# A one-core ViT tower kernel: attention's value product is turned round, and the front's work is reordered with shorter chains

## The chip, the cores and the metric

One Trainium2 chip, one of its cores. The metric is the device time of one execution in microseconds (us). The kernel before has a median of 241.06 us over three runs.

## The reference

576 tokens of width 192 (64 images of 9 patches; a patch has 4096 numbers) pass through one block:

```
y = layernorm(patches) @ W_proj + b ; h = layernorm(y)            # front
q = cos(layernorm(h)[:, :96]) * cos(theta)                        # 12 heads of 8, q = k = v
h = h + softmax(q q^T / sqrt(8), per image and head) q @ W_comb^T # attention
x = layernorm(h); top 2 of 8 experts by x @ router^T
h = h + sum over the 2: w * (silu(x Wg^T) * (x Wu^T)) Wd^T         # experts, hidden width 768
```

## The kernel before, in words

**Tiles and groups.** The tokens stand in 5 tiles of 117 (13 images), handled in three groups: tiles 0 and 1, tiles 2 and 3, tile 4. PSUM bank g belongs to group g. All order is written by hand: each engine has one list of work, the engines meet by semaphores, and SyncE (SP) issues all plain loads in its own written order.

**Embedding.** `embed(t)` on TensorE multiplies tile t (32 slices of 128) with `gw`, the projection scaled by the first norm's gain. For tile 0 `gw` is made slice group by slice group: groups 0 and 1 by VectorE (`gains`), groups 2 to 7 by ScalarE (`scaled`), which squares a part of the tile between them. `squares` on ScalarE and `square_adds` (GpSimd for tiles 0, 2, 4, VectorE for 1 and 3) make the sum of squares; `square_sum(t)` on TensorE closes it. The two input buffers alternate: `load_x(t)` waits until tile t-2 has been embedded and squared.

**Weights of the experts.** 17 MB come as 64 pieces of 264 KB through 7 staging buffers. A piece is loaded (SP), its high half is cast by ScalarE (`high_parts`, L697), its rest is taken by GpSimd or VectorE (`rests`, L413). Piece n may be loaded only once piece n-7 is split. GpSimd takes pieces 0 to 41 here, VectorE the others, two ahead of the expert loop and one in each of its first 20 steps.

**Front of a group.** `front(g)` on VectorE waits for the embedding and the sum of squares of the whole group (L1059 is its first instruction), applies the norms (`spreads`, `rsqrt`, all small ops in a dependent chain), scales to angles, reduces them to a turn (`reduce_angle`, four ops, L954 to L957), waits for ScalarE's cosine (L702 absolute value, L704 sine), multiplies by cos(theta) (L1083), copies q to `qx` (L1084) and writes two layouts of 16-bit high and low parts of q, `qab`: three ops of VectorE (L1088, L1089, L1091) and one copy of ScalarE (L713).

**Attention of a tile.** TensorE transposes `qab` (`turn_queries`), ScalarE copies it (`turned`, L717); `scores` are 4 mask matmuls (L1258) and 12 products (L1260) in four row strips of 32; ScalarE takes the exponential (`attend`, L726) into `probs`, fp32. `weigh` (L1271) then multiplies per head with the probabilities as stationary operand and 9 moving columns (8 values and a column of ones, which gives the softmax's denominator). `weighed(g)` on VectorE takes the reciprocal of the denominators (L1044) and multiplies (L1045). The result has tokens in the partitions, so `turn_outputs` transposes it on TensorE and `outputs` copies it on ScalarE (L736) before `project`.

**After it.** `normed(g)` adds and norms (L1098 is its first instruction), `turn_normed`, `rows` and `route` give the router's logits, `choose(g)` the top two (L1110 is its first instruction). Then come ranks and the expert loop: 16 chunks of 3 steps, whose first matmul is L1413. VectorE's order after the embedding is

```python
front(0); square_adds(3); front(1); weighed(0); front(2); weighed(1)
normed(0); normed(1); weighed(2); choose(0); normed(2); choose(1); choose(2)
```

Of the kernel before, what the change touches and what calls it, by code (L numbers as in the profile page):

```python
# [7 lines left out]
def vit_tower(nc, x, ln1_g, ln1_b, w_proj, b_proj, ln2_g, ln2_b, theta, w_comb, router,  # L8
# [37 lines left out]
    DX = DK + 1  # L46
# [17 lines left out]
    MAGIC = 1.5 * 2.0 ** 23  # L64
    TWO_PI_A = 6.28125
# [9 lines left out]
    POOL_PIECES = 42  # L75
    VEC_GAINS = 2
# [18 lines left out]
    with ctx:  # L95
# [68 lines left out]
        wcomb = sb("wcomb", [Q, D])  # L164
# [14 lines left out]
        qx = sb("qx", [P, TILES, HEADS, DX])  # L179

        QAB = TILES * 2 * HEADS * 4 * DK // 2
# [3 lines left out]
        qab = shared[:, 0:QAB].bitcast(f16).rearrange("p (s t h r d) -> p s t h r d", t=TILES, s=2, h=HEADS, r=4)  # L185
# [20 lines left out]
        rden = sb("rden", [P, 3, HEADS])  # L206
        o = sb("o", [P, 3, Q])
        oT = sb("oT", [Q, 3, TOK])
# [119 lines left out]
        side_ready = sem("side_ready")  # L328
# [6 lines left out]
        o_ready = sem("o_ready")  # L335
        oT_done = sem("oT_done")
# [82 lines left out]
        def _(sp):  # L419
# [44 lines left out]
            load_pieces(5, 12)  # L464
            load_x(3)
            load_x(4)

# [4 lines left out]
            load_pieces(12, 16)  # L472
# [3 lines left out]
            load_pieces(16, 44)  # L476
# [21 lines left out]
        def _(pool):  # L498
# [13 lines left out]
            g.memset(qx[:, :, :, :], 1.0)  # L512
# [37 lines left out]

            square_adds(0)
# [10 lines left out]
            rests(14, 34)  # L562
            low_parts(0)
            rests(34, 37)
            low_parts(1)
            rests(37, 39)
            low_parts(2)
            rests(39, POOL_PIECES)
# [94 lines left out]
        def _(sc):  # L663
# [35 lines left out]
            def cosine(n, dst, src):  # L699

                sc.wait_ge(angle_ready, n + 1)
                a.activation(src, src, ACT.Abs).then_inc(abs_done, 1)  # L702
                sc.wait_ge(abs_done, n + 1)
                a.activation(dst, src, ACT.Sin, bias=halfpi[0:TOK, 0:1], scale=-1.0).then_inc(cos_ready, 1)  # L704

            def cosine_of(gr):

                t0, t1 = GROUPS[gr]
                n = t1 - t0
                cosine(gr + 1, in_group(gr, n * Q, n * Q, TOK), in_group(gr, 0, n * Q, TOK))  # L710
                sc.wait_ge(q_ready, gr + 1)
                high = qab[0:TOK, 1, t0:t1].rearrange("p t h r d -> p (t h) r d")[:, :, 0:2, :]
                a.copy(high, spread(qx[0:TOK, t0:t1, :, 0:DK].rearrange("p t h d -> p (t h) d").rearrange("p h (o d) -> p h o d", o=1), 2, 2)).then_inc(side_ready, 1)  # L713
# [15 lines left out]

            def outputs(g):  # L730
                t0, t1 = GROUPS[g]
                n = t1 - t0
                sc.wait_ge(oT_done, g + 1)
                if g:
                    sc.wait_ge(proj_done, g)
                a.copy(oT[:, 0:n, :], in_group(g, 0, n * TOK, Q).rearrange("p (t c) -> p t c", t=n)).then_inc(oT_ready, 1)  # L736
# [42 lines left out]
            squares(1, 0, 3)  # L779
            for j in range(3, NG):  # L780
                squares(1, j, j + 1)
                high_parts(j - 3, j - 2)
            cosine(0, ctheta[0:TOK, :], ps[0:TOK, 4 * BANK:4 * BANK + Q])
            for j in range(NG):
                squares(2, j, j + 1)
                if j < 7:
                    high_parts(5 + j, 6 + j)
# [4 lines left out]
            high_parts(13, 14)  # L792
            squares(3, 5, 7)
            high_parts(14, 15)
            squares(3, 7, NG)
            squares(4, 0, 2)
            table(1, ACT.Exp)
            high_parts(15, 16)
            squares(4, 2, 3)
            high_parts(16, 17)  # L800
# [5 lines left out]
            high_parts(17, 18)  # L806
# [3 lines left out]
            high_parts(18, 19)  # L810
            squares(4, 7, NG)
            table(2, ACT.Sin)
            high_parts(19, 20)
            cosine_of(1)
            table(3, ACT.Exp)
            high_parts(20, 21)
            turned(2)
            high_parts(21, 22)
            attend(2)
            turned(3)  # L820
            outputs(0)
            high_parts(22, 24)
            attend(3)
            table(4, ACT.Sin)
            high_parts(24, 27)
            cosine_of(2)
            table(5, ACT.Exp)
            high_parts(27, 29)
            turned(4)
            high_parts(29, 30)  # L830
            attend(4)
            outputs(1)
            high_parts(30, 34)
            rows(0)
            high_parts(34, 36)
            both_choices(0)
            outputs(2)
            high_parts(36, 38)
            rows(1)
            high_parts(38, 40)  # L840
            rows(2)
            high_parts(40, 42)
# [3 lines left out]
            high_parts(42, 43)  # L846
# [33 lines left out]
            high_parts(43, 45)  # L880
            high = 45
            for n in range(NSTEP):
                c, r = divmod(n, STEPS)
                silu(n)
                if n >= 1:
                    hidden_high(n - 1)
                if r == 1 and c + 1 < CHUNKS:
                    rows_high(c + 1)
                if r == 2 and c:
                    finish(c - 1)  # L890
                if high < NP * E:
                    high_parts(high, high + 1)
                    high += 1
                if n == 2:
                    both_choices(2)
# [4 lines left out]
        def _(dve):  # L900
# [13 lines left out]
            def rsqrt(g, vv):  # L914
# [6 lines left out]
                for less, more in RSQRT_STEPS:  # L921
                    link(v.tensor_tensor(w, at, vv, ALU.mult))
                    link(v.scalar_tensor_tensor(w, w, -less, at, ALU.mult, ALU.mult))
                    link(v.scalar_tensor_tensor(y, w, more, at, ALU.add, ALU.mult))
                    at = y

            def spreads(g, src):
# [13 lines left out]
                rsqrt(g, vv)  # L941

            def normalize(g, dst, src):

                spreads(g, src)
# [47 lines left out]
            gains(1)  # L993
# [13 lines left out]
            for j in range(NW):  # L1007
                if j >= VEC_GAINS:
                    dve.wait_ge(w_in[j], 16)
                bias_sum(j)  # L1010
# [23 lines left out]
            def weighed(g):  # L1034
# [4 lines left out]
                if g:  # L1039

                    dve.wait_ge(oT_done, g)
                pv = in_group(g, 0, n * HEADS * DX, TOK).rearrange("p (h d) -> p h d", d=DX)
                rd = rden[0:TOK, 0:n, :].rearrange("p t h -> p (t h)")
                link(v.reciprocal(rd, pv[:, :, DK]))  # L1044
                v.tensor_tensor(o[0:TOK, 0:n, :].rearrange("p t (h d) -> p (t h) d", d=DK), pv[:, :, 0:DK],  # L1045
                                spread(rd.rearrange("p (h o) -> p h o", o=1), 2, DK), ALU.mult).then_inc(o_ready, 1)

            def front(g):
# [30 lines left out]
                link(normalize(g, lambda t: angles[:, (t - t0) * Q:(t - t0 + 1) * Q], lambda t: h0[0:TOK, t, :]))  # L1079
                reduce_angle((turned, angles), turns[0:TOK, 0:n * Q])  # L1080
# [3 lines left out]
                v.tensor_copy(qx[0:TOK, t0:t1, :, 0:DK], q.rearrange("p t (h d) -> p t h d", d=DK)).then_inc(q_ready, 1)  # L1084

                qs = spread(angles.rearrange("p (h o d) -> p h o d", o=1, d=DK), 2, 2)
                one, two = (qab[0:TOK, side, t0:t1].rearrange("p t h r d -> p (t h) r d") for side in range(2))
                link(v.tensor_copy(one[:, :, 0:4:2, :], qs))  # L1088
# [425 lines left out]
```

## Time and profile before

| | |
|---|---|
| median of 3 runs | 241.06 us (237.69 to 242.51) |
| the profiled execution | 241.39 us; span of its instructions 239.5 us |
| busy | PE 85%, PEld 69%, DVE 59%, ACT 57%, POOL 56% |
| mean granted TensorE clock | 0.871 of full |
| moved by DMA | 36.29 MB |

A busy share is a mean over stages with different limits: about 131 us pass before the first matmul of the expert loop, and about 108 us after it. Shares are read stage by stage.

### The profile page before, as it was taken

The numbers are of one execution on the slowest core, as the hardware profiler recorded it, in microseconds if no ns is written. First come the engines' busy times: TensorE is split into PE (matmuls) and PEld (weight loads), VectorE is DVE, ScalarE is ACT, GpSimd is POOL, SyncE is SP. The second block draws the span as 40 slices with busy tenths as digits, with TensorE's granted clock in tenths as the row PEclk, the third lists the DMA queues.
The fourth block names the chain that finished last, engine by engine and source line by source line (L and its number), as shares of the span: only waits on it lengthen the run. The fifth ranks groups of instructions, "written<-read, shape, count | busy, mean of one in ns | idle before, by whom it ended". The sixth has DMA issues, their size and how long they took to land.

```text
span 239.5 us, 4604 instructions
## 1 busy us (share of the span) xinstructions
PE 203.6 (85%) x1419; PEld 166.4 (69%) x1433; DVE 142.2 (59%) x490; ACT 137.2 (57%) x322; POOL 133.6 (56%) x186
## 2 busy tenths in 40 slices
PE   0898999898099996988874999999999999999960
PEld 0796999897089986968663577667667677766740
DVE  1993468970568548647377577777765544554430
ACT  0797479720876849754665676765564444444430
POOL 7166186993353797657488885675522233332222
PEclk9999999999659887555555599999999999999996
DMA  5999999299910066654367444776341112222221
GB/s 167 352 361 321 350 401 425 85 303 256 284 62 4 0 172 190 159 159 129 104 200 230 140 113 115 189 180 161 58 106 16 19 19 38 38 41 41 20 30 16
DMA packets 20384, 36.29 MB, mean 151 GB/s; under 512 B 3817, under 2 KB 10249, under 8 KB 19977
## 3 DMA queue, kind: packets, MB, share of 16 engines
q1 hardware_dynamic: 17417, 33.24, 44.7%
q0 software_dynamic: 2944, 2.76, 8.0%
q8 instruction: 12, 0.20, 0.4%
q14 instruction: 11, 0.09, 0.1%
HBM read 31.63 MB, written 4.36 MB: 150 GB/s over the span
## 4 chain that ended last, share of the span: by engine, by line
PE 64%; DMA 13%; ACT 10%; issue 5%; DVE 3%; POOL 1%; SPq 1%; POOLq 1%; ACTq 0%; DVEq 0%
PE ps L1225 11%; PE ps L1271 8%; DMA experts<-x_t 7%; DMA stage<-w_exp 5%; PE ps L1415 5%; PE ps L1425 4%; PE ps L1413 4%; PE ps L1418 4%; PE ps L1417 4%; ACT experts L767 4%; PE ps L1382 3%; PE ps L1414 3%; PE ps L1439 3%; PE ps L1441 3%; PE ps L1440 3%
## 5 line engine op out<-in xcount | busy, mean ns | idle before, releaser
L1225 PE MATMUL ps<-experts 128*117 128x193 f32 (+1 forms) x320 | 62.1, 355 | 8.0 <-DVE experts L962 6.1
L1225 PEld LDWEIGHTS ps<-experts 128*117 128x117 f32 (+1 forms) x320 | 57.9, 198 | 10.1 <-DMA experts<-x_t 7.5
L413 POOL TENSOR_TENSOR experts<-stage,experts 128x528 bf16<-128x528 f32 x42 | 49.0, 1195 | 19.0 <-ACT experts L697 19.0
L697 ACT CAST experts<-stage 128x528 f16<-128x528 f32 x64 | 39.1, 630 | 12.8 <-DMA stage<-w_exp 12.8
L1166 DVE TENSOR_TENSOR shared<-shared,ps 128x256 f32<-128x256 f32 x48 | 20.2, 421 | 38.2 <-ACT shared L852 35.6
L852 ACT ACTIVATE shared<-ps 128x256 f32<-128x256 f32 x48 | 18.5, 385 | 32.0 <-PE ps L1418 31.8
L643 POOL DMA_INDIRECT out<-shared x8 | 12.4, 1545 | 29.7 <-ACT shared L877 27.0
L534 POOL TENSOR_TENSOR experts<-experts 128x468 f32<-128x468 f32 x14 | 16.5, 1177 | 17.9 <-ACT experts L681 17.7
L643 POOL DMA_INDIRECT out<-shared,slot_row x8 | 13.0, 1625 | 21.9 <-ACT shared L877 21.9
L1439 PE MATMUL ps<-experts,shared 128*128 128x192 f16 (+1 forms) x96 | 23.6, 246 | 1.6 <-DVE shared L1171 1.6
L681 ACT ACTIVATE experts<-experts 128x468 f32<-128x468 f32 x39 | 22.4, 588 | 3.4 <-DMA experts<-x_t 1.8
L1440 PE MATMUL ps<-experts,shared 128*128 128x192 bf16 (+1 forms) x96 | 23.6, 246 | 0.0
L1441 PE MATMUL ps<-experts,shared 128*128 128x192 f16 (+1 forms) x96 | 23.6, 246 | 0.0
L1425 PEld LDWEIGHTS ps<-ident,shared 128*128 128x128 f32 x96 | 13.1, 143 | 11.9 <-issue 2.9
L1171 DVE TENSOR_TENSOR shared<-ps,shared 128x256 bf16<-128x256 f32 x48 | 20.1, 418 | 1.8 <-ACT shared L856 1.5
L1425 PE MATMUL ps<-ident,shared 128*128 128x128 f32 x96 | 19.0, 279 | 1.2 <-issue 0.8
L1415 PE MATMUL ps<-experts,shared 128*128 128x512 f16 (+1 forms) x48 | 18.7, 389 | 0.9 <-issue 0.2
L1413 PE MATMUL ps<-experts,shared 128*128 128x512 f16 (+1 forms) x48 | 18.7, 389 | 0.7 <-ACT shared L863 0.7
L1417 PE MATMUL ps<-experts,shared 128*128 128x512 f16 (+1 forms) x48 | 18.7, 390 | 0.0
L1418 PE MATMUL ps<-experts,shared 128*128 128x512 bf16 (+1 forms) x48 | 18.7, 390 | 0.0
L856 ACT CAST shared<-ps 128x256 f16<-128x256 f32 x48 | 17.7, 368 | 1.7 <-PE ps L1425 1.6
L413 DVE TENSOR_TENSOR experts<-stage,experts 128x528 bf16<-128x528 f32 x22 | 15.5, 703 | 1.0 <-ACT experts L697 1.0
(234 smaller groups left out, 385.7 us busy)
## 6 DMA issues: line engine op xcount, KB each, us to landing
stage<-w_exp SPq DMA_DIRECT2D x64, 264.0 KB
experts<-x_t SPq DMA_DIRECT2D x3, 1888.0 KB, 9.8
experts<-w_proj SPq DMA_DIRECT2D x8, 384.0 KB, 6.7
experts<-x_t SPq DMA_DIRECT2D x8, 236.0 KB, 6.9
experts<-x_t SPq DMA_DIRECT2D x2, 944.0 KB, 6.2
slot_x<-experts SPq DMA_DIRECT2D x1, 1032.0 KB, 12.5
shared<-slot_x SPq DMA_DIRECT2D x8, 129.0 KB, 2.2
out<-h SPq DMA_DIRECT2D x1, 351.0 KB
```

The costliest lines, as they stand in the source:

```text
L413: ops.tensor_tensor(lo_w[:, to + EW:to + EW + PW], stage[:, n % STAGES, :], hi_w[:, to:to + PW], ALU.subtract).then_inc(split_pool if on_p ...
L643: pool.indirect_dma_start(out=out, out_offset=bass.IndirectOffsetOnAxis(ap=rows, axis=0), in_=yc[:, c % YB, :], in_offset=None, compute_op ...
L697: a.copy(hi_w[:, to:to + PW], stage[:, n % STAGES, :]).then_inc(hi_done, 1)
L1225: last = mm(dst, xbuf[:, t % 2, k, 0:m], gw[:, k, :], start=k == 0, stop=k == KT - 1)
L1413: mm(dst, x1h[:, c % 2, 0, :], part_w(0, off, k1, 2 * BLK), start=True, stop=False)
L1415: mm(dst, x1l[:, c % 2, :], part_w(0, off, k1, 2 * BLK), start=False, stop=False)
L1417: mm(dst, x1h[:, c % 2, 1, :], part_w(0, off, k2, 2 * BLK), start=False, stop=False)
L1418: mm(dst, x1h[:, c % 2, 1, :], part_w(1, off, k2, 2 * BLK), start=False, stop=True).then_inc(gu_done, 1)
L1425: last = tr(pcol(4 + n % 2, h * P, P), hid[:, n % 2, h * P:(h + 1) * P], ident[:, :])
L1439: mm(y, hh[:, n % 2, h, :], part_w(0, off, col, D), start=k == 0, stop=False)
L1440: mm(y, hh[:, n % 2, h, :], part_w(1, off, col, D), start=False, stop=False)
L1441: last = mm(y, hl[:, n % 2, h, :], part_w(0, off, col, D), start=False, stop=end)
```

## The change: what it does

- **Loads.** Tile 3 is loaded after piece 8 (before: after piece 11), tile 4 after piece 11; pieces 12 to 15 now stand ahead of the blank rows that SP writes to memory, not behind them.
- **gw.** Groups alternate: even ones by VectorE, odd ones by ScalarE; ScalarE squares half of tile 0 between them and the rest after it. GpSimd starts its sums only after VectorE's four groups.
- **ScalarE's order.** The cosine of group 0 and the squares of tile 3 come ahead of piece 10's cast and those after it. ScalarE has cast 41 pieces ahead of the loop, not 45; GpSimd splits 38, not 42; the first four steps of the loop take two pieces each, not one.
- **Angles.** `normalize` scales by 1/(2 pi) at once; two ops replace the four of `reduce_angle`, and ScalarE's absolute value goes.
- **q.** VectorE writes one high and one low copy (`qhl`), and a copy into `qv`, where each head has 32 columns, zero but for its 8 values. ScalarE makes both layouts of `qab` out of `qhl`, three copies.
- **weigh.** Per head, `qv` (32 columns) is the stationary operand and the probabilities stream (117 columns). Head (a, b) writes partitions 32b to 32b+31; three heads add up into one strip. Twelve more matmuls with columns of ones (`den_sum`) give the denominators, spread in the same layout. The output comes transposed, so `turn_outputs` and `outputs` go; `weighed` takes the reciprocal of, and multiplies, 128 x 234 elements of a two-tile group.

```diff
             load_x(2)
-            load_pieces(5, 12)
+            load_pieces(5, 9)
             load_x(3)
+            load_pieces(9, 12)
             load_x(4)
+            load_pieces(12, 16)
...
-            load_pieces(12, 16)
+            load_pieces(16, 20)
...
+            pool.wait_ge(gw_ready, NW // 2)
             square_adds(0)
...
+                a.activation(in_group(gr, n * Q, n * Q, TOK), in_group(gr, 0, n * Q, TOK), ACT.Sin,
+                             bias=halfpi[0:TOK, 0:1], scale=-FULL_TURN).then_inc(cos_ready, 1)
+                sc.wait_ge(halves_ready, gr + 1)
...
+                a.copy(one.rearrange("p h (o l) d -> p h o (l d)", o=2),
+                       spread(both.rearrange("p h (o l) d -> p h o (l d)", o=1), 2, 2))
+                for l in range(2):
+                    last = a.copy(two[:, :, 2 * l:2 * l + 2, :], spread(both[:, :, l:l + 1, :], 2, 2))
...
-            squares(0, 0, 2)
-            for j in range(VEC_GAINS, NW):
+            for j in range(1, NW, 2):
                 scaled(j)
-                squares(0, j, j + 1)
+                squares(0, j // 2, j // 2 + 1)
             sc.wait_ge(tok_done, 1)
             a.copy(c1_row, ps[ONE_Q:TOKX, emb_at(0):emb_at(0) + D]).then_inc(c1_ready, 1)
...
-            squares(3, 0, 3)
+            squares(3, 0, 2)
+            high_parts(9, 10)
+            squares(3, 2, 3)
             cosine_of(0)
-            high_parts(12, 13)
-            squares(3, 3, 5)
...
+            squares(3, 3, NG)
+            high_parts(10, 13)
             squares(4, 0, 2)
             table(1, ACT.Exp)
...
+                w = n * TOK
+                link(v.reciprocal(rden[:, 0:w], in_group(g, w, w, P)))
+                v.tensor_tensor(oT[:, 0:w], in_group(g, 0, w, P), rden[:, 0:w], ALU.mult).then_inc(oT_ready, 1)
...
+                whole = turns[0:TOK, 0:n * Q]
+                link(v.tensor_scalar(whole, angles, 0.25, MAGIC, ALU.add, ALU.add))
+                v.scalar_tensor_tensor(angles, whole, MAGIC, angles, ALU.subtract, ALU.subtract).then_inc(angle_ready, 1)
...
+                link(v.tensor_copy(high, qs))
+                v.tensor_tensor(low, qs, high, ALU.subtract).then_inc(halves_ready, 1)
...
-                for h in range(HEADS):
-                    a, b = divmod(h, HB)
-                    c = g * BANK + (i * HEADS + h) * DX
-                    last = mm(ps[0:TOK, c:c + DX], probs(t)[0:TOK, b, a, :], qx[0:TOK, t, h, :], start=True, stop=True)
+                w = (GROUPS[g][1] - GROUPS[g][0]) * TOK
+                for den in (0, 1):
+                    for h in range(HEADS):
+                        a, b = divmod(h, HB)
+                        at = a * HB * GROUP + b * GROUP
+                        c = g * BANK + den * w + i * TOK
+                        who = den_sum[0:TOK, a, :] if den else qv[0:TOK, t % SLOTS, at:at + GROUP]
+                        last = mm(ps[b * GROUP:(b + 1) * GROUP, c:c + TOK], who, probs(t)[0:TOK, b, a, :],
+                                  start=a == 0, stop=a == HA - 1)
```

## Rows read from the trace of the kernel before

**Rows 1.** Windows by stage: window, length, busy us (instructions) per engine, PEclk, DMA share, GB/s.

```profile
58.80:65.90 7.10, 0.00 (x0) 0.00 (x0) 3.26 (x5) 5.03 (x10) 2.38 (x2) 0.71 1.01 287
65.90:72.00 6.10, 6.09 (x42) 5.48 (x43) 3.78 (x17) 4.50 (x9) 3.52 (x3) 0.50 0.15 60
93.00:131.20 38.20, 30.58 (x174) 27.35 (x175) 24.45 (x121) 24.04 (x53) 27.07 (x30) 0.50 0.56 160
131.20:239.50 108.30, 98.26 (x771) 68.27 (x785) 60.36 (x163) 55.08 (x159) 48.42 (x64) 0.96 0.36 76
```

**Rows 2.** Chain of work that ended last, its longest transfer: start, us, what.

```profile
48.70 12.11 DMA stage<-w_exp
```

**Rows 3.** Timeline of SP's issues from tile 2's load on: start, us, what.

```profile
25.43 0.52 SPq L425 DMA_DIRECT2D experts<-x_t  x1
...
35.19 12.01 SPq L425 DMA_DIRECT2D experts<-x_t  x2
47.25 0.43 SPq L470 DMA_DIRECT2D slot_x<-experts  x1
...
48.70 5.46 SPq L438 DMA_DIRECT2D stage<-w_exp  x4
```

**Rows 4.** Issue to landing of the loads of tiles 2 to 4 (line 425).

```profile
DMA to landing us min/median/max: 8.2/9.8/10.6
```

**Rows 5.** Timeline of ScalarE: the copy of q's layout, then the stall.

```profile
50.30 0.51 ACT L713 CAST shared<-qx 117x384 f16<-117x384 f32 x1 [0.82 <-DVE qx L1084]
60.83 0.63 ACT L697 CAST experts<-stage 128x528 f16<-128x528 f32 x1 [10.02 <-DMA stage<-w_exp]
```

**Rows 6.** Timeline of TensorE: tiles 2 and 3 embedded, then scores, weigh, a sum.

```profile
36.08 10.76 PE L1225 MATMUL ps<-experts 128*117 128x193 f32 x64 [0.20 <-DMA experts<-x_t]
...
48.01 10.74 PE L1225 MATMUL ps<-experts 128*117 128x193 f32 x64
65.91 1.73 PE L1236 MATMUL ps<-share,experts 128*117 128x1 f32 x8 [7.16 <-DVE experts L1021]
...
76.59 0.40 PE L1258 MATMUL ps<-mask 32*117 32x351 f16 x4
...
77.08 2.23 PE L1225 MATMUL ps<-experts 128*117 128x193 f32 x12
79.15 2.53 PE L1271 MATMUL ps<-qx,yy 117*117 117x9 f32 x24
...
93.68 4.89 PE L1271 MATMUL ps<-qx,shared 117*117 117x9 f32 x24
```

**Rows 7.** Timeline of VectorE from front(1) to choose(0) and normed(2).

```profile
67.77 0.16 DVE L1059 COPY small<-ps 117x2 f32<-117x2 f32 x1 [1.92 <-PE ps L1236]
...
78.91 0.37 DVE L954 TENSOR_SCALAR ps<-ps 117x192 f32<-117x192 f32 x1
...
82.80 0.37 DVE L1083 TENSOR_TENSOR ps<-ps,ctheta 117x192 f32<-117x192 f32 x1 [2.35 <-ACT ps L704]
83.48 0.55 DVE L1088 CAST shared<-ps 117x384 f16<-117x384 f32 x1
89.11 0.16 DVE L1059 COPY small<-ps 117x1 f32<-117x1 f32 x1 [3.42 <-PE ps L1236]
97.83 0.27 DVE L954 TENSOR_SCALAR ps<-ps 117x96 f32<-117x96 f32 x1
104.60 0.31 DVE L1044 RECIPROCAL rden<-ps 117x24 f32<-117x24 f32 x1 [3.49 <-PE ps L1271]
110.28 0.55 DVE L1098 TENSOR_TENSOR h<-h,ps 117x384 f32<-117x384 f32 x1 [1.16 <-PE ps L1285]
114.82 0.23 DVE L1044 RECIPROCAL rden<-ps 117x12 f32<-117x12 f32 x1 [0.62 <-PE ps L1271]
118.45 0.17 DVE L1110 COPY logit<-ps 117x16 f32<-117x16 f32 x1 [3.11 <-PE ps L1301]
120.15 0.35 DVE L1098 TENSOR_TENSOR h<-h,ps 117x192 f32<-117x192 f32 x1
```

More of the change, by code:

```diff
@@ L511, in _ @@
             g.memset(ones_b[:, :], 1.0)
-            g.memset(qx[:, :, :, :], 1.0)
+            g.memset(qv[:, :, :], 0.0)
+            link(g.memset(den_sum[:, :, :], 0.0))
+            for a in range(HA):
+                g.memset(den_sum[:, a, a * DK:(a + 1) * DK], 1.0)
+            g.memset(den_sum[:, 0, HA * DK:GROUP], 1.0)
             g.memset(cum[:, :, :], 0.0)
@@ L709, in cosine_of @@
                 n = t1 - t0
[L710 to L713, printed above, removed]
+                sc.wait_ge(angle_ready, gr + 2)
+                a.activation(in_group(gr, n * Q, n * Q, TOK), in_group(gr, 0, n * Q, TOK), ACT.Sin,
+                             bias=halfpi[0:TOK, 0:1], scale=-FULL_TURN).then_inc(cos_ready, 1)
+                sc.wait_ge(halves_ready, gr + 1)
+                both = qhl[0:TOK, 0:n].rearrange("p t h l d -> p (t h) l d")
+                one, two = (qab[0:TOK, side, t0 % SLOTS:t0 % SLOTS + n].rearrange("p t h r d -> p (t h) r d") for side in range(2))
+                a.copy(one.rearrange("p h (o l) d -> p h o (l d)", o=2),
+                       spread(both.rearrange("p h (o l) d -> p h o (l d)", o=1), 2, 2))
+                for l in range(2):
+                    last = a.copy(two[:, :, 2 * l:2 * l + 2, :], spread(both[:, :, l:l + 1, :], 2, 2))
+                last.then_inc(qab_ready, n)
             def turned(t):
@@ L879, in _ @@
             rows_high(0)
-            high_parts(43, 45)
-            high = 45
+            high_parts(39, 41)
+            high = 41
             for n in range(NSTEP):
@@ L890, in _ @@
                     finish(c - 1)
-                if high < NP * E:
-                    high_parts(high, high + 1)
-                    high += 1
+                for _ in range(2 if n < 4 else 1):
+                    if high < NP * E:
+                        high_parts(high, high + 1)
+                        high += 1
                 if n == 2:
@@ L1006, in _ @@
             dve.wait_ge(bias_in, 16)
-            for j in range(NW):
-                if j >= VEC_GAINS:
-                    dve.wait_ge(w_in[j], 16)
+            gains(4)
+            bias_sum(0)
+            gains(6)
+            for j in range(1, NW):
+                dve.wait_ge(w_in[j], 16)
                 bias_sum(j)
@@ L1202, in _ @@
                     slot_facts(c - 1)
-                if rest < NP * E:
-                    rests(rest, rest + 1)
-                    rest += 1
+                for _ in range(2 if n < 4 else 1):
+                    if rest < NP * E:
+                        rests(rest, rest + 1)
+                        rest += 1
             hidden_low(NSTEP - 1)
@@ L1284, in project @@
                 for i in range(t1 - t0):
[L1285 removed]
+                    last = mm(in_group(g, i * 256, D, TOK), oT[:, i * TOK:(i + 1) * TOK], wcomb[:, :], start=True, stop=True)
                 last.then_inc(proj_done, 1)
```

174 lines of the change are left out of this document (73 added, 101 removed).

## The prediction

> **What bounds the kernel now.** I read the windows by stage first. After 131.2 us the expert loop keeps TensorE busy 98.3 of 108.3 us, and the change leaves that work alone; so the question is the 131 us ahead of it. There two things show [rows 1]: 7.1 us (58.8 to 65.9) in which TensorE does nothing while the DMA engines are full, and a long stretch from 93 us on with no engine full and TensorE's clock granted at 0.50, its 1.2 GHz level.
>
> The chain of waits names the hole: a transfer of a weight piece, 12.11 us [rows 2]. SP's timeline says why: tile 3's load is issued at 35.19 and tile 4's just before the blank rows go out at 47.25; pieces 12 to 15 follow at 48.70, behind both [rows 3]. ScalarE's list wants piece 12 ahead of the last squares of tile 3, so it stands still for 10.02 us, to 60.83 [rows 5]. TensorE has finished tile 3 at 48.01 + 10.74 = 58.75 and waits 7.16 us for the sum of squares [rows 6]; VectorE's `front(1)` starts at 67.77 [rows 7].
>
> From there VectorE's list is the path: it is one dependent chain, and its idle stretches are waits for others: 2.35 (cosine), 3.42 (tile 4's embedding), 3.49 (`weigh`), 1.16 (`project`) and 3.11 us (the router) [rows 7].
>
> **The change, part by part.**
>
> *Tile 0's gains (nothing).* Splitting the groups over two engines ends tile 0 and 1 earlier, but tile 2's matmuls start when their load lands (0.20 us of wait, 36.08) [rows 6]. That load is issued at 25.43 after the same five pieces as before [rows 3] and lands no sooner than 8.2 us later [rows 4], at 33.6. So the gain is between 0 and 2.5 us; I take 0. The work moved to VectorE lies beside the wait for this load; without that cover it would cost little more than the gain.
>
> *The hole.* Piece 12 is no longer ahead of tile 3's squares, which wait only for tile 3 (issued by 35.19, landed within 10.6 us, so by 45.8 [rows 3, 4]) and for `front(0)`. So the eight matmuls of the sum follow tile 3 at 58.75; they took 1.73 us at half the clock [rows 6], 0.87 at full. `front(1)` starts at 59.7 instead of 67.77: 8.1 us. Tile 4's load, issued at 46.9, the same condition as before, lands by 57.5 at the latest [rows 4]; what is late next is piece 12 behind it, which ScalarE now wants before the squares of tile 4 and before the first `turned`, about 60: 2 us or so of slack. TensorE no longer stops, so I expect embedding and attention to 78 us at the 2.4 GHz level; before, the clock fell to 0.50 right after the hole [rows 1].
>
> *front(1).* 67.77 to 78.91 (11.14 us) stays [rows 7]. Two of four ops of 0.37 to 0.40 remain: +0.8, 71.6. ScalarE's cosine: before, 2.35 us of wait, held up by its table load and casts; these stay, the absolute value goes. Between 0.5 and 2.35, I take 1.5: 73.1. Then four ops on 192 columns (product, high, low, `qv`), 0.37 each: 74.6. The three ops of 384 columns, about 0.55 [rows 7], are gone. ScalarE gets three copies (768 and twice 384 columns, the latter 0.51 [rows 5]; together about 1.7 us) for one copy and the absolute value; they end at 76, before TensorE wants them.
>
> *weighed(0).* The reciprocal grows from 24 to 234 columns. 24 cost 0.31, 12 cost 0.23 [rows 7]: 6.7 ns a column, so 0.31 + 210 x 0.0067 = 1.7 us, plus 0.4 for the product: 76.7. This is VectorE time that the change adds, 1.4 us a group; in exchange two transposes, a copy on ScalarE and their hops leave the path.
>
> *weigh.* Nothing in this trace shows matmuls into column strips. One record of 193 columns takes 10.74 / 64 = 0.168 us, 0.87 ns a column [rows 6], so a record of 117 takes 0.102. There are 24 products of two records each: 4.9 us a tile if they run one after another, twice the 2.4 of before (2.53, and 4.89 at half the clock [rows 6]). The lower bound is the row strips of `scores`: 16 matmuls between 76.59 and 77.08 [rows 6], 0.031 us each, so 48 x 0.031 = 1.5 us. Consecutive products go to different strips, but the two records of one product share a strip and must follow each other; then two strips overlap at a time: 2.45 us. I take that, no change of length.
>
> The Trainium skill, "TensorE: Matmul & The Clock Gate", Part 3 (packing small matmuls), measures 2.38 times for three column strips; by it the estimate is 4.9 / 2.38 = 2.1 us. The same section says a weight load runs beside a matmul only when it is for other rows, which speaks against the change, since all 32-column loads here use the same rows. In the expert loop, where every product uses all rows, matmuls and loads are busy 98.3 + 68.3 us in 108.3 us [rows 1], so loads do lie beside matmuls of the same rows.
>
> *front(2).* It waits for tile 4's sum. On TensorE, from 59.7: tile 4's 10.75, two scores and two turns 1.7, two `weigh` 4.9, waits for ScalarE's copies and exponentials about 0.8, the sum 0.5: 78.3. So VectorE waits 1.6. Then 8.72 us (89.11 to 97.83 [rows 7]), two ops 0.6, cosine 0.5, four ops of 0.27: 89.2.
>
> *weighed(1)* needs `weigh(3)`: two `weigh` and a `project` after the scores of tile 3, with the clock perhaps falling in between. From no wait to 3.3 us; I take 0.5, then 2.1: 91.8. *normed(0), normed(1)*: from 110.28 to 114.20 (114.82 less its 0.62 of wait) is 3.92 each [rows 7]: 99.6. *weighed(2)*, 117 columns: 0.23 + 105 x 0.0067 + 0.3 = 1.2: 100.8. *choose(0)* waits for the router of group 0, which comes after `weigh(4)`: 0 to 2.6 (before 3.11), I take 1.2; its length is 120.15 - 118.45 = 1.7 [rows 7]: 103.7. From *normed(2)* to the loop nothing changes: 131.2 - 120.15 = 11.05 [rows 1, 7]. The loop starts at 114.8, 16.4 us earlier.
>
> *The loop.* Eight more casts and rests in its first four steps (four on ScalarE, four on VectorE, which takes over GpSimd's last four pieces): the first two steps run at half the clock and hide theirs; two may show, 0 to 1 us, I take 0.5. With 49 pieces cast after four steps the supply then stands as before.
>
> Sum: 239.5 - 16.4 + 0.5 = 223.6 us of span; the profiled execution lies 1.9 above its span: **225.5 us**. That execution (241.39) stands 0.3 above the median.
>
> **The rivals.**
>
> 1. *Column strips run freely, TensorE never on the path* (weigh 1.5): `front(2)` waits 0.2 instead of 1.6, the waits of `weighed(1)` and `choose(0)` go (1.7), the cosine comes 1 us earlier: 225.5 - 4.1 = 221.4. For it: the row strips. Against: the record pairs.
> 2. *One after another* (weigh 4.9): +4.9 before `front(2)`, about +3 before `weighed(1)`, +2 before `choose(0)`: 235.4.
> 3. *Weight loads stand in line with the matmuls*, as the skill's rule above would have it: a 117-column load takes at most 2.4 / 24 = 0.1 us [rows 6], so 32 columns 0.027, 48 of them 1.3 us per `weigh`: two before `front(2)`, one before `choose(0)`: 229.4. Against it: the busy times in rows 1.
> 4. *The hole moves*: ScalarE now stands before piece 12 or 13 ahead of `turned(0)`. If these land 5 us after they are due, 5 us return: 230.5. For it: DMA is full in that stretch [rows 1].
> 5. *The gain is given back in the loop*: its pieces are wanted 16 us earlier; if loads or splits pace it, up to all 16.4 return: 241. Against it: each expert's pieces stand split at least two steps ahead by the written order.
> 6. *Slower*: `weigh` streams one after another and the clock does not hold, so 9.8 us each, and tile 4 takes 21.5. From 59.7 that is 21.5 + 19.6 + 4 = 104.8 for the start of `front(2)` against 89.1 before [rows 7] (+15.7), less some 4 us of shorter chains: about 253. It decides when a `weigh` costs over (89.1 - 59.7 - 10.75 - 3) / 2 = 7.8 us, so only at half the clock.
>
> **The numbers.** Forecast 0.43, rivals 1 to 6: 0.20, 0.12, 0.06, 0.10, 0.05, 0.04. Within 2% (236.2 to 245.9, about what a measurement tells from no change) lie rival 5 and a part of rival 2: 0.09; slower 0.05; faster 0.86. The range runs from rival 1 with the first gain of 2.5 us in it, 219, to rival 2, 235; rivals 5 and 6 and the tails are left out.
>
> **What would show it.** Right: no idle time of TensorE over 2 us between 36 and 78; `front(1)` near 59.7 and `front(2)` near 78; reciprocals of 1.7 us; a `weigh` of about 2.45 us at full clock; the loop's first matmul near 115. Wrong: a wait of ScalarE on a weight piece near 55 to 62, a `weigh` near 5 us, clock at 0.50 before 75, or a loop longer than 109 us.

## The result and the profile after

The changed kernel takes **223.72 us** (median of ten runs, 221.16 to 225.03) against 241.42 us for the kernel before, measured beside it: a ratio of 0.9295, 95% interval 0.923 to 0.9361. Forecast were 225.5 us with a range of 219 to 235. The profiled execution took 222.62 us, with a span of 220.7 and a mean granted clock of 0.921; its sum is set below against the forecast's 223.6 us of span.

The windows by stage of the changed kernel (window, length, busy us and instructions of PE, PEld, DVE, ACT, POOL, then PEclk, DMA share, GB/s) answer to [rows 1]:

```profile
58.80:65.90 7.10, 6.46 (x87) 5.85 (x89) 5.14 (x27) 6.26 (x11) 5.49 (x5) 1.00 1.03 235
65.90:72.00 6.10, 6.10 (x115) 5.44 (x106) 5.51 (x24) 5.88 (x11) 5.04 (x5) 1.00 0.16 33
72.00:78.00 6.00, 4.70 (x35) 4.53 (x33) 4.56 (x14) 4.75 (x10) 6.00 (x16) 1.00 0.35 96
115.00:220.70 105.70, 95.84 (x766) 66.97 (x777) 61.94 (x166) 53.97 (x159) 47.50 (x57) 0.97 0.38 84
```

The 7.1 us in which TensorE did nothing are gone, and its clock reads 1.00 (2.4 GHz) to 78 us, where it read 0.71 and then 0.50 before. All five engines now share that stretch: ScalarE is as busy as TensorE. The last row, most of the expert loop, is TensorE's as before: 95.8 of 105.7 us.

VectorE's timeline of the changed kernel (start, us, line, operation, tiles, and in brackets the idle time ahead of it and what ended that) answers to [rows 7]:

```profile
60.07 0.16 DVE L1060 COPY small<-ps 117x2 f32<-117x2 f32 x1 [3.81 <-PE ps L1239]
...
72.94 0.37 DVE L1087 TENSOR_TENSOR ps<-ps,ctheta 117x192 f32<-117x192 f32 x1 [0.97 <-ACT ps L711]
...
74.27 1.61 DVE L1046 RECIPROCAL yy<-ps 128x234 f32<-128x234 f32 x1
...
76.47 0.16 DVE L1060 COPY small<-ps 117x1 f32<-117x1 f32 x1 [0.16 <-PE ps L1239]
...
87.89 1.62 DVE L1046 RECIPROCAL yy<-ps 128x234 f32<-128x234 f32 x1
...
93.10 1.67 DVE L949 TENSOR_SCALAR xs<-h,mv,rs 117x192 f32<-117x192 f32 x2
...
97.93 0.67 DVE L949 TENSOR_SCALAR xs<-h,mv,rs 117x192 f32<-117x192 f32 x2
...
99.63 0.17 DVE L1114 COPY logit<-ps 117x16 f32<-117x16 f32 x1
```

`front(1)` starts at 60.07 instead of 67.77, `front(2)` at 76.47 instead of 89.11, `choose(0)` at 99.63 instead of 118.45. The brackets tell more than the starts: ahead of `front(2)`, the second reciprocal and `choose(0)`, where 3.42, 3.49 and 3.11 us were waited before, stand 0.16 us, nothing and nothing. Only the pair at 93.10, with which `normed(0)` writes `xs` for its two tiles, takes longer than its twin at 97.93.

TensorE's timeline of the changed kernel (same columns), with the first matmul of the expert loop, answers to [rows 6]:

```profile
29.07 0.57 PE L1239 MATMUL ps<-share,experts 128*117 128x1 f32 x4 [1.17 <-POOL experts L542]
...
36.60 1.71 PE L1228 MATMUL ps<-experts 128*117 128x193 f32 x9
...
65.20 0.81 PE L1278 MATMUL ps<-shared,qv 117*32 117x117 f32 x24
65.83 0.79 PE L1278 MATMUL ps<-shared,den_sum 117*32 117x117 f32 x24
66.55 0.40 PE L1261 MATMUL ps<-mask 32*117 32x351 f16 x4
...
78.51 0.40 PE L1261 MATMUL ps<-mask 32*117 32x351 f16 x4 [1.81 <-ACT qabT L724]
...
112.07 0.59 PE L1411 MATMUL ps<-experts,shared 128*128 128x512 f16 x1 [0.72 <-ACT shared L862]
```

A whole `weigh`, 48 records, runs from 65.20 to 66.55: 1.35 us. The loop begins at 112.07 (131.2 before) and lasts 108.6 us (108.3 before). So the whole gain lies ahead of the loop.

Medians are over all executions and ratios over the undisturbed ones; the profiled executions of e3 and e4 were disturbed, some per cent longer at a lower clock, and only single stretches are read from them.

### The profile page after: what moved, and what is told of

Same layout as the page of the kernel before. It is cut to its first block, busy times and chain, and to the rows that moved or that the text cites. A ratio compares the mean times of both kernels' runs of the same rounds, so it can differ in the third digit from the quotient of the medians.

```text
span 220.7 us, 4824 instructions
## 1 busy us (share of the span) xinstructions
PE 187.0 (85%) x1534; PEld 148.7 (67%) x1548; DVE 147.8 (67%) x487; ACT 135.8 (62%) x314; POOL 131.9 (60%) x187
## 4 chain that ended last, share of the span: by engine, by line
PE 46%; ACT 15%; DVE 14%; POOL 9%; issue 8%; DMA 5%; POOLq 1%; ACTq 0%; DVEq 0%
PE ps L1228 6%; PE ps L1413 5%; PE ps L1423 4%; PE ps L1411 4%; PE ps L1416 4%; PE ps L1415 4%; POOL h L540 4%; ACT experts L704 4%; DMA stage<-w_exp 4%; PE ps L1412 3%; PE ps L1380 3%; ACT L760 3%; PE ps L1437 3%; PE ps L1439 3%; PE ps L1438 3%
## 5 line engine op out<-in xcount | busy, mean ns | idle before, releaser
L1228 PE MATMUL ps<-experts 128*117 128x193 f32 (+1 forms) x320 | 58.7, 343 | 7.6 <-DVE experts L963 6.4
L1228 PEld LDWEIGHTS ps<-experts 128*117 128x117 f32 (+1 forms) x320 | 55.6, 191 | 8.9 <-DMA experts<-x_t 7.7
L413 POOL TENSOR_TENSOR experts<-stage,experts 128x528 bf16<-128x528 f32 x38 | 44.5, 1197 | 9.6 <-ACT experts L704 9.6
L851 ACT ACTIVATE shared<-ps 128x256 f32<-128x256 f32 x48 | 18.6, 387 | 31.3 <-PE ps L1416 30.4
L1437 PE MATMUL ps<-experts,shared 128*128 128x192 f16 (+1 forms) x96 | 23.7, 246 | 1.6 <-DVE shared L1175 1.6
L413 DVE TENSOR_TENSOR experts<-stage,experts 128x528 bf16<-128x528 f32 x26 | 18.2, 709 | 1.1 <-ACT experts L704 1.0
```

The source lines that it names most:

```text
L413: ops.tensor_tensor(lo_w[:, to + EW:to + EW + PW], stage[:, n % STAGES, :], hi_w[:, to:to + PW], ALU.subtract).then_inc(split_pool if on_p ...
L1228: last = mm(dst, xbuf[:, t % 2, k, 0:m], gw[:, k, :], start=k == 0, stop=k == KT - 1)
L1437: mm(y, hh[:, n % 2, h, :], part_w(0, off, col, D), start=k == 0, stop=False)
```

## The experiments

The start of `front(1)` moves by up to 2 us from run to run of code that is the same up to there (58.70 to 60.66 in the kernels below), by when the loads land and by whether the clock falls on the way. TensorE's timeline of e9, a repetition of the changed kernel, shows the latter in tile 1:

```profile
29.06 7.18 PE L1228 MATMUL ps<-experts 128*117 128x193 f32 x32
```

These matmuls take 5.51 us in the changed kernel's own execution. In e9 the clock reads 0.50 from 30 to 32 us, behind a stop of 1.16 us; the changed kernel has the same stop, 1.17 us, and its clock stays at 1.00. So beside each time stands, where it helps, the stretch from `front(1)`'s start to the loop's first matmul: 52.0 us in the changed kernel, 53.0 in e9.

**e1 and e2: each half alone.** e1 is the kernel before with the order of the loads, the alternating gains, ScalarE's list and GpSimd's share of the change; e2 is the changed kernel with those put back.

```diff
             load_x(2)
-            load_pieces(5, 12)
+            load_pieces(5, 9)
             load_x(3)
+            load_pieces(9, 12)
             load_x(4)
+            load_pieces(12, 16)
...
-            high_parts(12, 13)
-            squares(3, 3, 5)
+            squares(3, 3, NG)
+            high_parts(10, 13)
```

These are lines of e1 against the kernel before; e2 has the same ones turned round, against the changed kernel.

> The kernel before with only the changed order of the front (loads, gains, ScalarE's list, 38 pieces for GpSimd, two pieces in the first four steps); attention, angles and q layouts as before. Theory 1 (the hole in front of the sum of tile 3 and the clock that fell behind it are worth more than the new attention): VectorE's front(1) starts near 60 instead of 67.8, the clock holds to about 75, front(2) starts near 78 instead of 89.1: about 230.5 us. Rival A (the order carries nearly all, since the old weigh lay beside VectorE's chain): 225 or less. Rival B (the gain of the order is given back to the old attention's waits): 237 or more.

> The changed kernel with the order of the front put back as it was; attention, angles and q layouts as changed. Theory 1: the hole stands again (TensorE idle about 7 us to 66, front(1) near 67.8, clock at half behind it), later waits stay short: about 233 us, so that the two parts' gains add up to no more than the whole 17.7. Rival A: 239 or more. Rival B (attention carries most of it): 228 or less.

e1 took 236.89 us (ratio 0.9797, interval 0.9752 to 0.9843), e2 233.23 us (0.9624, 0.9574 to 0.9675). e2 came as expected. e1 did not: the hole went and `front(1)` came at 58.92, and yet the time is 6 us over what the sum gave. It came nearest to the rival in which the gain is given back. Windows of e1 (columns as above):

```profile
66.00:68.00 2.00, 2.00 (x30) 1.92 (x30) 1.86 (x10) 0.79 (x3) 1.92 (x2) 1.00 0.04 8
68.00:70.00 2.00, 2.00 (x10) 1.99 (x9) 1.76 (x9) 2.00 (x3) 0.38 (x2) 0.64 0.00 0
70.00:72.00 2.00, 2.00 (x10) 1.99 (x10) 1.46 (x5) 1.97 (x4) 1.92 (x2) 0.50 0.00 0
```

TensorE's timeline of e1:

```profile
64.67 2.53 PE L1274 MATMUL ps<-qx,shared 117*117 117x9 f32 x24
...
70.75 4.75 PE L1274 MATMUL ps<-qx,yy 117*117 117x9 f32 x24
75.34 7.17 PE L1228 MATMUL ps<-experts 128*117 128x193 f32 x32
```

VectorE's timeline of e1, the start of `front(2)`:

```profile
82.94 0.16 DVE L1063 COPY small<-ps 117x1 f32<-117x1 f32 x1 [6.18 <-PE ps L1239]
```

TensorE is busy for all 6 us of these windows, and its granted clock falls to 0.50 all the same. The second `weigh` then takes 4.75 us, tile 4's last matmuls run slowly, and VectorE waits 6.18 us for them: of the 8.9 us won at `front(1)`, 6.2 are left at `front(2)`. By the ratios the halves alone win 2.0% and 3.8%, together 7.1%: some 3 us belong to neither half (by the three intervals, an estimate of 1 to 5 us).

**e5: is it the old `weigh` that takes the clock?** e1 with one product in place of twelve:

```diff
-                for h in range(HEADS):
-                    a, b = divmod(h, HB)
-                    c = g * BANK + (i * HEADS + h) * DX
-                    last = mm(ps[0:TOK, c:c + DX], probs(t)[0:TOK, b, a, :], qx[0:TOK, t, h, :], start=True, stop=True)
+                c = g * BANK + i * HEADS * DX
+                last = mm(ps[0:TOK, c:c + HEADS * DX], probs(t)[0:TOK, 0, 0, :], qx[0:TOK, t, :, :], start=True, stop=True)
```

> The kernel with only the order changed (236.9 us), with the twelve short products of each weigh (24 records that move 9 columns each) replaced by one product that moves all 108 columns with the first head's probabilities; the other eleven heads' probabilities are left out. Theory 1 (the old short products pull the granted clock down although TensorE never rests there): the clock stays at 1.00 to past 76 us, front(2) starts at about 77 us instead of 82.9, and with the later weighs gone too the time is about 227 us. Rival (the 1.35 us stop of TensorE at 60.5 us, or something else in that stretch, takes the clock): it still reads 0.50 between 70 and 76 us, front(2) starts at 79 us or later, and the time is 231 us or more.

The other eleven heads' probabilities are left out, and a `weigh` is 2 records instead of 24. 226.35 us (0.9396, 0.9331 to 0.9461), as theory 1 had it. Windows of e5:

```profile
68.00:70.00 2.00, 1.99 (x13) 1.68 (x12) 1.69 (x13) 2.00 (x4) 1.71 (x2) 1.00 0.00 0
70.00:72.00 2.00, 2.00 (x14) 2.00 (x13) 1.86 (x6) 1.97 (x4) 1.84 (x3) 1.00 0.00 0
```

TensorE's timeline of e5, the stop and the sum of tile 4:

```profile
62.62 0.40 PE L1261 MATMUL ps<-mask 32*117 32x351 f16 x4 [1.34 <-ACT qabT L719]
...
74.20 0.47 PE L1239 MATMUL ps<-share,experts 128*117 128x1 f32 x4
```

The stop of 1.34 us is still there, as in e1 (1.35 us, at 60.48), and the clock stays at 1.00. So it was not the stop: with the short products gone, the clock holds. The kernel before shows too that no stop is needed. There TensorE has been busy since 65.91 us, the second `weigh` ends at 81.7 [rows 6], and the clock falls behind it (window of the kernel before, columns as above):

```profile
81.00:84.00 3.00, 3.00 (x17) 2.99 (x17) 1.17 (x3) 2.13 (x6) 2.92 (x13) 0.70 0.00 0
```

What in the short products does it, their few columns or their many weight loads, no run separates.

From tile 3's sum to tile 4's, TensorE needs 14.8 us here (59.45 to 74.20) and 23.7 in e1 (58.65 to 82.36). Of the 9.0 us, two `weigh` of 2.46 us against two of 0.37 are 4.2; the other 4.8 us are the clock. This is the likely source of what belongs to neither half, though no run prices it by itself: without the new `weigh`, the new order brings TensorE's work together only to run it at 1.2 GHz.

**e6: what is a `weigh` worth?** Every record twice:

```diff
-                for den in (0, 1):
+                for den in (0, 1, 0, 1):
```

> The changed kernel (223.7 us) with every record of weigh issued twice, so that a weigh takes 2.7 us at full clock, somewhat more than the 2.45 us of the forecast. Theory 1 (the forecast's sum is right in how a weigh reaches VectorE, and only its length was mis-sized): two weighs lie ahead of front(2), which had 0.16 us of wait, so it starts 2.5 us later, and the waits ahead of weighed(1) or choose(0) come back with 1 to 1.5 us: 227 to 228 us. Rival (VectorE and ScalarE set the pace, weigh lies beside them): at most 225 us, and front(2) within 1 us of 76.5.

225.99 us (0.9378, 0.9313 to 0.9443): about 2.3 us more, and from `front(1)` to the loop 55.1 instead of 52.0 to 53.0. By its time this lies midway between the two expectations; `front(2)`, at 80.41 instead of 76.47, is nearer to theory 1. VectorE's timeline of e6:

```profile
75.67 0.37 DVE L1087 TENSOR_TENSOR ps<-ps,ctheta 117x192 f32<-117x192 f32 x1 [3.12 <-ACT ps L711]
...
80.41 0.16 DVE L1060 COPY small<-ps 117x1 f32<-117x1 f32 x1 [1.37 <-PE ps L1239]
...
92.39 1.62 DVE L1046 RECIPROCAL yy<-ps 128x234 f32<-128x234 f32 x1 [1.30 <-PE ps L1278]
```

The waits that the forecast had put ahead of `front(2)` (1.6 us) and `weighed(1)` (0.5 us) are there as soon as a `weigh` takes what the forecast gave it or a little more. But the wait that grows most is a third one: 3.12 us for the cosine of group 1, 0.97 in the changed kernel. Of the 2.15 us between them, 1.2 come from `weigh`: on TensorE the first tile's stands ahead of the second tile's scores, and ScalarE waits for these (1.40 us, 0.19 in the changed kernel) and takes the cosine only after them. The other 0.9 are not `weigh`'s: in this execution ScalarE had waited 2.95 us for a weight piece, to 58.44, and the first tile's scores were late already. The clock stays at 1.00 from 64 to 80 us, so 2.7 us of this `weigh` do not take it down where 2.5 us of the old one did.

**e3: must products of one strip follow each other?** The heads taken strip by strip, three of a strip in a row:

```diff
-                        a, b = divmod(h, HB)
+                        b, a = divmod(h, HA)
```

> The changed kernel with weigh's 24 products in another order: the three heads of one column strip in a row, not one head per strip in turn. Same products, same sums. Theory 1 (products overlap because consecutive ones go to different strips; a record can't start ahead of one issued before it): 21 of 24 records of each half stand in line, 42 x 0.102 = 4.3 us a weigh at full clock instead of 1.35; front(2) starts about 5 us later, whole kernel about 231 to 234 us. Rival (strips are filled out of order from a queue, or the records are simply shorter than the serial estimate): weigh stays at 1.35 us and the kernel at 223.7.

224.27 us (0.9245, 0.9184 to 0.9306): the time does not move. TensorE's timeline of e3, the first records of a `weigh` and what follows the last:

```profile
65.70 1.18 PE L1278 MATMUL ps<-shared,qv 117*32 117x117 f32 x20
...
68.04 0.40 PE L1261 MATMUL ps<-mask 32*117 32x351 f16 x4
```

A `weigh` takes 2.34 us instead of 1.35, both at a clock of 1.00, from the order alone. The theory that a strip's products wait for each other in full would have needed over 4 us, the rival no change: both missed. Where the 1.0 us more per `weigh` goes is not shown. In e3's trace it arrives at VectorE, as waits of 2.43 us for the cosine, 1.14 ahead of `front(2)` and 1.84 ahead of the second reciprocal; yet the median stays, and the mean granted clock of the other executions of e3, 0.94, lies above the changed kernel's 0.91 to 0.93.

**e8: what is the reciprocal worth?** The three reciprocals become copies; the division is left out.

```diff
-                link(v.reciprocal(rden[:, 0:w], in_group(g, w, w, P)))
+                link(v.tensor_copy(rden[:, 0:w], in_group(g, w, w, P)))
```

> The changed kernel (223.7 us) with the three reciprocals replaced by copies of the same width (the sums are multiplied by the denominators; the division is left out). A copy of 234 columns should take about 0.4 us instead of 1.61. Theory 1 (ScalarE's and TensorE's chains stand right behind VectorE's): the 1.2 us of group 0 go into the wait ahead of front(2), those of group 1 mostly into a wait ahead of normed(1), and only about 1 us is saved: 222.5 to 223. Rival (the forecast's sum, in which each reciprocal lies on the path): 1.2 + 1.2 + 0.6 = 3 us are saved, 220.7.

222.08 us (0.9235, 0.9162 to 0.9308), 51.5 us from `front(1)` to the loop: 1.6 us saved by the medians, 0.5 by this stretch, nearer to theory 1 than to the rival. VectorE's timeline of e8:

```profile
72.80 0.39 DVE L1046 COPY yy<-ps 128x234 f32<-128x234 f32 x1
...
75.01 0.16 DVE L1060 COPY small<-ps 117x1 f32<-117x1 f32 x1 [1.38 <-PE ps L1239]
...
92.29 0.56 DVE L1102 TENSOR_TENSOR h<-h,ps 117x384 f32<-117x384 f32 x1 [0.43 <-PE ps L1286]
...
97.73 0.17 DVE L1114 COPY logit<-ps 117x16 f32<-117x16 f32 x1 [1.02 <-PE ps L1302]
```

The copy takes 1.22 us less, and some 3 us of VectorE's work go with the three. Three waits for TensorE come up in their place, 2.8 us together. So behind VectorE's list TensorE's, with ScalarE's copies between, stands close.

**e4: tile 0's squares earlier.** GpSimd does not wait for VectorE's gains, and ScalarE squares the rest of tile 0 ahead of its copy of the first row.

```diff
-            pool.wait_ge(gw_ready, NW // 2)
             square_adds(0)
...
+            squares(0, NW // 2, NW)
             sc.wait_ge(tok_done, 1)
             a.copy(c1_row, ps[ONE_Q:TOKX, emb_at(0):emb_at(0) + D]).then_inc(c1_ready, 1)
-            squares(0, NW // 2, NW)
```

> The changed kernel; GpSimd's sums of tile 0 no longer wait for VectorE's four gain groups, and ScalarE makes the last four squares of tile 0 before the copy that waits for the end of its embedding. Theory 1 (the new order of tile 0 made its sum late: TensorE stood 1.17 us in tile 1 for it and the load of tile 2 went out 0.9 us later): the stop goes, load at 25.4, tile 2 starts 0.5 to 1.2 us earlier and the whole is 222.5 to 223.2 us. Rival (GpSimd and VectorE get in each other's way, the gains take longer and the embedding of tile 0 ends later): 223.7 to 225.

223.41 us (0.922, 0.9171 to 0.9269): no difference. TensorE's stop in tile 1 is gone, and tile 2's load goes out at 25.06 instead of 26.31 (with the order unchanged, e6 to e10 have 25.26 to 26.27). But ScalarE's copy is now late, and the stop stands one step earlier, 2.13 us instead of 0.40 ahead of tile 1; its matmuls then take 7.18 us, as the clock reads 0.50 from 26 to 28 us (TensorE's timeline of e4):

```profile
24.08 7.18 PE L1227 MATMUL ps<-experts 128*117 128x193 f32 x32 [2.13 <-ACT h L776]
```

**e7: the cosine ahead of the casts.** ScalarE takes the sine as soon as its table is loaded; the casts (the pieces in the new second argument) fill its wait for the halves.

```diff
             table(2, ACT.Sin)
-            high_parts(17, 19)
-            cosine_of(1)
+            cosine_of(1, (17, 19))
...
-            high_parts(22, 25)
-            cosine_of(2)
+            high_parts(22, 23)
+            cosine_of(2, (23, 24))
             table(5, ACT.Exp)
+            high_parts(24, 25)
```

> The changed kernel (223.7 us) with ScalarE's cosine of groups 1 and 2 ahead of the weight casts that stood before it; the casts fill ScalarE's wait for the halves instead. Theory 1 (the casts hold the cosine, and VectorE's list is the path): the waits of 0.97 and 1.11 us ahead of the product with the cosine shrink to about 0.5 each, and the time falls by 0.8 to 1.2 us, to 222.5 to 222.9. Rival (TensorE's chain of turns, scores and weighs ends together with VectorE's): what VectorE wins it waits for later, and the time stays within 0.3 us of 223.7.

222.81 us (0.9168, 0.9077 to 0.9259): the median is theory 1's, but the interval overlaps the changed kernel's, and the trace shows nothing won ahead of the loop: 53.7 us from `front(1)` on. The two waits did shrink, to 0.46 and 0.38 us. What took the gain was neither theory's. VectorE's timeline of e7:

```profile
91.41 2.34 DVE L951 TENSOR_SCALAR xs<-h,mv,rs 117x192 f32<-117x192 f32 x2
...
96.90 1.28 DVE L951 TENSOR_SCALAR xs<-h,mv,rs 117x192 f32<-117x192 f32 x2
```

These are the pairs with which `normed` writes `xs`. They took 0.67 us each in the kernel before, 1.67 and 0.67 in the changed kernel; here they lose 2.3 us against 0.67 each, 1.3 us more than in the changed kernel. GpSimd was casting without a pause from 88.99 to 95.94, and busy again, with shorter operations, from 97.00.

**e9 to e11: GpSimd held back, and all together.** e9 is the changed kernel again, run beside the other two. e10 adds two waits to GpSimd's list; e11 has these (ahead of pieces 26 and 29), e7's order, and e4 with two squares moved instead of four.

```diff
-            rests(14, 30)
+            rests(14, 27)
+            pool.wait_ge(xn_ready, 1)
+            rests(27, 29)
+            pool.wait_ge(xn_ready, 2)
+            rests(29, 30)
```

> The changed kernel once more, as the measure for the two kernels beside it: 223.7 us, within half a per cent. Its pairs of operations that write xs for groups 0 and 1 should again show one at about 0.67 us and one at 1.5 us or more, by where GpSimd's casts happen to fall.

> The changed kernel with GpSimd holding two of its casts back until VectorE has written xs of group 0 and of group 1; nothing else is moved. Theory 1 (a VectorE operation from SBUF to SBUF, as the one that writes xs, does not run while GpSimd casts; with the 1.67 us pair it lost 1.0 us in the profiled execution): both pairs take 0.67 us, normed(1) starts 1 us earlier, and the time is 222.5 to 223.2 us. Rival (the long pair is an accident of the record, or TensorE's project(1) would not have been ready earlier): the pairs shrink or not, but normed(1) waits instead, and the time stays within 0.4 us of 223.7.

> Three edits on the changed kernel: ScalarE's cosine ahead of the casts, two casts of GpSimd held back until xs of groups 0 and 1 is written, and two more of tile 0's squares on ScalarE ahead of its copy of the first row, with GpSimd adding them without waiting for the scaled gains. Theory 1 (each removes a wait on VectorE's list or ahead of it: about 1.1 us of the cosine, 1.0 to 2.3 us of xs, and the 1.17 us stop of TensorE in tile 1): 220.5 to 221.5 us. Rival (what is won ahead of 100 us is waited for at the router and the casts): 222.5 us or more.

e9: 222.64 us (0.9288, 0.9204 to 0.9372). e10: 221.82 us (0.9224, 0.9125 to 0.9324). e11: 220.83 us (0.922, 0.9136 to 0.9303). VectorE's timeline of e10:

```profile
93.05 0.67 DVE L953 TENSOR_SCALAR xs<-h,mv,rs 117x192 f32<-117x192 f32 x2
94.46 0.56 DVE L1106 TENSOR_TENSOR h<-h,ps 117x384 f32<-117x384 f32 x1 [0.74 <-PE ps L1290]
97.71 0.67 DVE L953 TENSOR_SCALAR xs<-h,mv,rs 117x192 f32<-117x192 f32 x2
```

GpSimd's timeline of e10, the casts that were held:

```profile
93.80 2.33 POOL L413 TENSOR_TENSOR experts<-stage,experts 128x528 bf16<-128x528 f32 x2 [0.65 <-DVE xs L953]
```

With GpSimd still, both pairs take 0.67 us (e9: 1.54 and 0.67), so the length of a pair is set by GpSimd's casts: this is shown. What it is worth is less: `normed(1)` at once waits 0.74 us for `project(1)`, and the medians, 0.8 us apart, are not told apart by their intervals. The Trainium skill ("SBUF — State Buffer", SBUF: two separate sides) says that VectorE, in some of its operations, and GpSimd share one pair of ports, which one instruction holds to its end while the other stands still; the trace agrees, with 0.67 us alone and 2.34 us (e7) beside casts of 1.19.

In e11 the waits at which the three edits aim are all short (TensorE's timeline, the start of tile 2, and then VectorE's):

```profile
35.12 5.18 PE L1234 MATMUL ps<-experts 128*117 128x193 f32 x30 [0.56 <-DMA experts<-x_t]
```

```profile
71.24 0.37 DVE L1093 TENSOR_TENSOR ps<-ps,ctheta 117x192 f32<-117x192 f32 x1 [0.46 <-ACT ps L714]
...
91.48 0.67 DVE L955 TENSOR_SCALAR xs<-h,mv,rs 117x192 f32<-117x192 f32 x2
92.93 0.55 DVE L1108 TENSOR_TENSOR h<-h,ps 117x384 f32<-117x384 f32 x1 [0.78 <-PE ps L1292]
```

Tile 2 starts at 35.12 instead of 36.60 and waits for nothing but its load, though with the old sums it also started at 34.95 (e8) and 35.33 (e7); the loop starts at 110.37. The median is 1.8 us under e9's, as theory 1 had it, and five of e11's six runs lie below e9's fastest; but the intervals of the two ratios overlap. Its median is the lowest of this study, while e4, e7 and e10 have ratios as low (0.922, 0.9168 and 0.9224). From `front(1)` to the loop it takes 51.5 us, e10 51.9. That its edits make it faster is likely and not shown.

## Why the prediction came out as it did

The time came within 1% (225.5 against 223.72), but the chain that gave it was rival 1's: `weigh` under 1.5 us, 0.16 us of wait ahead of `front(2)`, none ahead of `weighed(1)` and `choose(0)`. Rival 1 priced that at 4.1 us under the forecast; the span came 2.9 us under it, because `front(1)` (+0.4), the cosine of group 2 (+0.6) and `normed` (+0.8) went the other way, while the rest came shorter by tenths of a us. Term by term, on the profiled execution:

| term | forecast | measured | difference |
|---|---|---|---|
| start of `front(1)` | 59.7 | 60.07 | +0.4 |
| from there to `front(2)` | 18.6 | 16.4 | -2.2 |
| `front(2)` to `weighed(1)`, its wait included | 11.4 | 11.4 | 0 |
| `weighed(1)` | 2.1 | 2.0 | -0.1 |
| `normed(0)`, `normed(1)` | 7.8 | 8.65 | +0.8 |
| `weighed(2)` and the wait of `choose(0)` | 2.4 | 1.1 | -1.3 |
| `choose(0)` | 1.7 | 1.5 | -0.2 |
| `normed(2)` to the loop | 11.1 | 11.0 | -0.1 |
| the loop | 108.8 | 108.6 | -0.2 |
| span | 223.6 | 220.7 | -2.9 |

- **weigh (mis-sized).** Forecast 2.45 us, bounds 1.5 to 4.9; measured 1.35, below them. The failed argument is "the two records of one product share a strip and must follow each other; then two strips overlap at a time": the 48 records come at 0.028 us each, nearer than the row strips of `scores` (0.031), which had been taken as the floor. e3 shows what of it is true: neighbours of one strip do cost, 1.0 us a `weigh`. But even there a record comes every 0.049 us, half of the 0.102 that the forecast gave a record by itself; whether neighbouring strips overlap there, or a record into a strip is shorter than that, no run shows. The Trainium skill ("TensorE: Matmul & The Clock Gate", Part 3) measures 2.38 times for three strips, and by it the prediction had an estimate of 2.1 us. Against the forecast's 4.9 the measured 1.35 is 3.6 times, with four strips; against e3's order it is 1.7 times. The rule of the Trainium skill (same section) that a weight load runs beside a matmul only for other rows, from which rival 3 came, would have added time; here the 48 loads, all for the same rows, fit into the 1.35 us.
- **The waits of `front(2)`, `weighed(1)`, `choose(0)` (followed from it).** e6 puts a `weigh` of 2.7 us in, and the first two come back with 1.37 and 1.30 us; that of `choose(0)` does not. So the way from `weigh` to VectorE was read rightly in part. The forecast gave the cosine of group 1 a wait of 1.5 us that did not depend on `weigh`; e6 shows that it does, by 1.2 us for 1.35 us more of `weigh`.
- **Tile 0's gains (missed; the price is not shown).** The prediction put them between 0 and 2.5 us of gain and excluded a loss. It had followed the gains and not the squares: half of tile 0's squares now stand behind ScalarE's copy of the first row, and GpSimd's sums start at 16.05, behind a wait of 9.01 us, so TensorE stops for 1.17 us, until 29.07. Every execution with this order has the stop (0.65 to 1.18 us); the kernel before, e4 and e11 do not. Tile 2 starts at 36.60 instead of 36.08 [rows 6], but with the same order also at 34.95 (e8) and 36.82 (e9), so a loss of 0.5 us is not told from this spread.
- **The hole (right), the clock (right in the trace, wrong in its reason).** `front(1)` came 7.7 us earlier, 8.1 forecast, and nothing took the hole's place. But the clock was said to hold because "TensorE no longer stops". e1 has no hole either, and the clock falls all the same; e5 points to the short products. Nor does the clock hold in every execution: in e9 it falls in tile 1. The forecast's two halves were not independent, and a reader who had taken only the order from it would have been 6 us short.
- **The reciprocal.** 1.61 us against 1.7 forecast, the price per column read from 12 and 24 columns. The sum put all of it on the path; e8 shows that 3 us less of it win 0.5 to 1.6.
- **`normed` (missed).** 3.92 us each had been taken from before, where the pairs of `xs` met no cast of GpSimd or only the end of one. One of them now falls on a cast, 1.0 us. A length taken over from the old trace held only for its place in time.
- **cosine, loop, outside the span.** 0.97 us of wait against 1.5 for group 1, 1.11 against 0.5 for group 2; 108.6 against 108.8; 1.9 against 1.9. Pieces were no new bound in this execution: ScalarE waited 0.35 us for one, once (in e6's, 2.95 us ahead of the first scores, as rival 4 feared, at a price of some 0.9 us).

## What to carry to other kernels

Where two edits meet on one engine, price each with the other absent too: here the order was worth 2.0% with the old product (e1) and 3.3% with the new one (e2 against the whole), and with the old product TensorE's clock fell. When a long wait has gone, look for the list that ends right behind it: after this change TensorE's stands close behind VectorE's, and an edit that takes 3 us off VectorE's (e8) wins 0.5 to 1.6. Ask also which other engine's list a step holds up: a longer `weigh` held up the cosine (e6). A duration copied from the old trace is safe only if what ran beside it then runs beside it still.

## What the runs showed of the hardware

- TensorE's granted clock can fall while the engine is busy without a break: from 1.00 (66 to 68 us) to 0.50 (70 to 72 us) in e1, behind 24 records that move 9 columns each, and to a mean of 0.70 (81 to 84 us) in the kernel before. With one product of 108 columns instead (e5), or with 48 or 96 records of 117 columns into four strips (the changed kernel, e6), it stays at 1.00 there, in e5 through a stop of 1.34 us. Behind a stop of 1.16 or 1.17 us in tile 1 the same kernel shows both: 1.00 in one execution, 0.50 in another (e9).
- 48 records of 117 fp32 columns into four strips of 32 columns take 1.35 us at 2.4 GHz when neighbours go to different strips, 2.34 when three products of a strip follow one another (e3), and 2.5 at 1.2 GHz (82.02 to 84.52 in the changed kernel).
- A pair of VectorE operations from SBUF to SBUF took 0.67 us with GpSimd still, 1.54 to 2.51 beside its casts of 1.19 us (e9, e5), and 1.28 beside operations of 0.43 and 0.68 us (e7).
